# A two-layer graph network: first and last attention steps reordered on every engine, with a second tile for the last transposes

### What is the reference?

```python
# first layer
x = layernorm(x + relu((adj @ x) @ W.T + b))
# second layer
q, k, v = x @ Wq.T + bq, x @ Wk.T + bk, x @ Wv.T + bv
a = q @ k.T / sqrt(256) + adj + adj
x = layernorm(x + softmax(a, axis=-1) @ v)
```

### Which lines change?

The middle steps keep their order. In the first step PE computes all scores of tile 1 ahead of the first `attend`, ACT starts the exponentials of tile 0 ahead of the HI parts of v, DVE adds the last adjacency chunks and takes the maximum earlier, and SP loads an adjacency chunk ahead of one store of z and another ahead of a deal. In the last two steps PE computes the last score chunks ahead of the products of tile 30, so that eight products follow one another; DVE adds the last adjacency chunks ahead of some LO parts; POOL makes all LO parts of tile 31 ahead of the normalisation of tile 30 (`finish`). For tile 31 the odd chunks are transposed into `pT_last`, which lies in slot 0 of the adjacency ring, so that a transpose waits for the LO parts of two chunks before.

```diff
+    pT_last = [pT, at("pT_last", [P, CT, P], F32, R_WORK + 44 * KB)]
     adj_ring = at("adj_ring", [P, AR, SCW], F32, R_WORK + 44 * KB)
...
             store_z(GROUPS // 2 - 1, 0)
-            store_z(GROUPS // 2 - 1, 1)
             for c in range(AR, SC):
                 sp.wait_ge(s_ready, c - AR + 1)
                 load_adj(0, c)
+                if c == AR:
+                    store_z(GROUPS // 2 - 1, 1)
...
-                deal(t, slot, 2)
+                if not first:
+                    deal(t, slot, 2)
                 if ahead >= 1:
                     sp.wait_ge(s_ready, SC * (t + 1) + 2)
                     load_adj(t + 1, 3)
+                if first:
+                    deal(t, slot, 2)
...
-            feed(0, 0, False)
+            feed(0, 0, False, first=True)
```

On PE (the general `step` only loses its branches for the first and the last step):

```diff
+            def first_step():
+
+                score(0, 1, 0)
+                pe.wait_ge(zv_ready, 4 * (GROUPS - 1) + HALVES)
+                project_v(GROUPS // 2 - 1, 1, False, o_bank)
+                for c in range(1, SC):
+                    score(0, 1, c)
+                pe.wait_ge(zv_ready, 4 * GROUPS)
+                attend(0, 0, 0)
+                move_sums(0, 0)
+                attend(0, 0, 1)
+
+            def last_steps(i):
+
+                score(i, 1, 0)
+                attend(i - 1, 1, 2)
+                score(i, 1, 1)
+                score(i, 1, 2)
+                attend(i - 1, 1, 3)
+                score(i, 1, 3)
+                move_sums(2 * i, 0)
+                for c in range(SC):
+                    attend(i, 0, c)
+                move_sums(2 * i + 1, 1)
+                for c in range(SC):
+                    attend(i, 1, c)
...
-            step(TILES // 2 - 1, 0)
-            step(TILES // 2 - 1, 1, last=True)
-            attend(TILES // 2 - 1, 1, 2)
-            attend(TILES // 2 - 1, 1, 3)
+            last_steps(TILES // 2 - 1)
```

On ACT:

```diff
-            v_hi(GROUPS // 2 - 1, 1, o_bank)
-            step(0, 0, first=True)
+            for c in range(SC):
+                exp(0, 0, c)
+                if c == 1:
+                    v_hi(GROUPS // 2 - 1, 1, o_bank)
+            for c in range(HC - PP):
+                pT_hi_part(0, c)
             step(1, 1)
...
+            step(TILES - 2, 0)
+            exp(TILES - 1, 1, 0)
             for c in range(HC - PP, HC):
-                pT_hi_part(TILES - 1, c)
+                pT_hi_part(TILES - 2, c)
+            for c in range(1, SC):
+                exp(TILES - 1, 1, c)
+            for c in range(HC):
+                pT_hi_part(TILES - 1, c, pT_last[c // PP % 2])
```

On DVE:

```diff
-            def transpose_p(t, c):
-
-                chunk_ready(dve, t if c else t - 1, (c - 1) % SC)
+            def transpose_p(t, c, turned=None, after=1):
+
+                chunk_ready(dve, t if c >= after else t - 1, (c - after) % SC)
...
+            def step(i, slot, before_last=False):
...
                 transpose_p(t, 1)
-                if not first:
-                    residual(*behind)
-                    residual_stats(*behind)
+                if before_last:
+                    add_adj(*ahead, 2)
+                residual(*behind)
+                residual_stats(*behind)
                 pT_lo(t, 1)
-                if not last:
+                if not before_last:
                     add_adj(*ahead, 2)
                 transpose_p(t, 2)
-                pT_lo(t, 2)
-                if not last:
-                    add_adj(*ahead, 3)
-                    whole_max(t + 1, 1 - slot)
+                if not before_last:
+                    pT_lo(t, 2)
+                add_adj(*ahead, 3)
+                whole_max(t + 1, 1 - slot)
+                if before_last:
+                    pT_lo(t, 2)
                 invert_sum(t, slot)
                 transpose_p(t, 3)
+
+            def first_step():
+
+                add_adj(0, 1, 0)
+                for pair in range(2):
+                    v_lo(GROUPS // 2 - 1, 1, pair, o_bank)
+                add_adj(0, 1, 1)
+                transpose_p(0, 0)
+                pT_lo(0, 0)
+                add_adj(0, 1, 2)
+                transpose_p(0, 1)
+                add_adj(0, 1, 3)
+                whole_max(1, 1)
+                pT_lo(0, 1)
+                transpose_p(0, 2)
+                pT_lo(0, 2)
+                invert_sum(0, 0)
+                transpose_p(0, 3)
+
+            def last_step(i):
+
+                t = 2 * i + 1
+                pT_lo(t - 1, 3)
+                transpose_p(t, 0)
+                transpose_p(t, 1, pT_last[1], after=2)
+                pT_lo(t, 0)
+                pT_lo(t, 1, pT_last[1])
+                transpose_p(t, 2, after=2)
+                residual(i, 0)
+                residual_stats(i, 0)
+                pT_lo(t, 2)
+                transpose_p(t, 3, pT_last[1], after=2)
+                invert_sum(t, 1)
+                pT_lo(t, 3, pT_last[1])
```

On POOL:

```diff
-            with pool.Fori(2, TILES // 2) as i:
+            with pool.Fori(2, TILES // 2 - 1) as i:
...
+            pieces(TILES - 2)
+            finish(TILES // 2 - 2, 1, True)
+            pT_lo(TILES - 2, 3)
+            for c in range(SC):
+                pT_lo(TILES - 1, c, pT_last[c % 2])
+            finish(TILES // 2 - 1, 0, True)
```

More of the change, by code:

```diff
@@ L363, in deal, with feed @@
                                  scores[:, slot, c * SCW + a * AW:c * SCW + (a + 1) * AW]).then_inc(p_dealt[c], 16)
-            def feed(i, slot, again, ahead=2):
+            def feed(i, slot, again, ahead=2, first=False):
                 t = 2 * i + slot
@@ L584, in _, with step @@
                       ).then_inc(c_moved, 1)
-            def step(i, slot, first=False, last=False):
+            def step(i, slot):
                 t = 2 * i + slot
                 behind, ahead = (i - 1 + slot, 1 - slot), (i + slot, 1 - slot)
-                if not last:
[L591 to L596, removed]
-                if not last:
[L598 to L602, removed]
+                score(*ahead, 0)
+                attend(*behind, 2)
+                score(*ahead, 1)
+                attend(*behind, 3)
                 move_sums(t, slot)
-                if not last:
-                    score(*ahead, 2)
+                score(*ahead, 2)
                 attend(i, slot, 0)
-                if not last:
-                    score(*ahead, 3)
+                score(*ahead, 3)
                 attend(i, slot, 1)
-            step(0, 0, first=True)
+            def first_step():
[21 more added lines that the diff above has]
+                    attend(i, 1, c)
+            first_step()
             step(0, 1)
@@ L725, in exp, with pT_hi_part, step @@
                                accum_out=row_sum_of[:, slot, c:c + 1]).then_inc(p_ready, 1)
-            def pT_hi_part(t, c):
+            def pT_hi_part(t, c, turned=None):
                 act.wait_ge(pT_raw, SC * t + c // PP + 1)
                 need(act, pv_done, HC * t + c - 3)
-                act.activation(pT_split[:, c % 4, HI], pT[:, c % PP * GT:(c % PP + 1) * GT],
+                turned = turned or pT
+                act.activation(pT_split[:, c % 4, HI], turned[:, c % PP * GT:(c % PP + 1) * GT],
                                ACT.Copy).then_inc(pT_hi, 1)
-            def step(t, slot, first=False):
+            def step(t, slot):
                 exp(t, slot, 0)
-                if not first:
[L737 to L745, removed]
-                    pT_hi_part(t, c)
-            v_hi(GROUPS // 2 - 1, 1, o_bank)
-            step(0, 0, first=True)
+                for c in range(HC - PP, HC):
+                    pT_hi_part(t - 1, c)
+                for c in range(1, SC):
+                    exp(t, slot, c)
+                for c in range(HC - PP):
+                    pT_hi_part(t, c)
+            for c in range(SC):
+                exp(0, 0, c)
+                if c == 1:
+                    v_hi(GROUPS // 2 - 1, 1, o_bank)
+            for c in range(HC - PP):
+                pT_hi_part(0, c)
             step(1, 1)
-            with act.Fori(1, TILES // 2) as i:
+            with act.Fori(1, TILES // 2 - 1) as i:
                 step(2 * i, 0)
                 step(2 * i + 1, 1)
+            step(TILES - 2, 0)
+            exp(TILES - 1, 1, 0)
             for c in range(HC - PP, HC):
-                pT_hi_part(TILES - 1, c)
+                pT_hi_part(TILES - 2, c)
+            for c in range(1, SC):
+                exp(TILES - 1, 1, c)
+            for c in range(HC):
+                pT_hi_part(TILES - 1, c, pT_last[c // PP % 2])
         @block.vector
@@ L923, in whole_max, with pT_lo @@
                 dve.tensor_tensor(exp_bias[:, slot, :], c, row_max[:, :], ALU.subtract).then_inc(max_ready, 1)
-            def transpose_p(t, c):
-                chunk_ready(dve, t if c else t - 1, (c - 1) % SC)
+            def transpose_p(t, c, turned=None, after=1):
+                chunk_ready(dve, t if c >= after else t - 1, (c - after) % SC)
```

(34 more changed lines are left out.)

### What did one profiled run look like?

One profiled execution on the slowest core, in us unless ns is written; L12 is line 12 of the kernel. 1 busy time (PEld: TensorE's weight loads), 2 busy tenths in 40 slices (PEclk: granted clock), 3 DMA queues, 4 the chain that ended last, 5 costly groups with the idle time before them and its releaser, 6 DMA issues.

```text
span 1214.3 us, 22281 instructions
## 1 busy us (share of the span) xinstructions
PE 1180.9 (97%) x6266; PEld 1005.7 (83%) x6266; DVE 810.3 (67%) x1384; ACT 497.0 (41%) x741; POOL 599.9 (49%) x1086
## 2 busy tenths in 40 slices
PE   7999999999999998999999999999999999999985
PEld 7888888888888886888888888888888888888874
DVE  6666566566555684767767767767767767767654
ACT  6533333333432672343343343343343343343441
POOL 0277777777777520243444444444444444443443
PEclk9999999999999999999999999999999999999997
DMA  7666666666664587989888889888888889788872
GB/s 261 217 214 217 232 213 217 227 219 216 229 220 152 170 249 184 205 206 212 204 204 214 204 211 211 200 213 215 194 219 216 191 216 214 199 215 215 199 157 42
DMA packets 153000, 249.33 MB, mean 205 GB/s; under 512 B 16560, under 2 KB 111536, under 8 KB 152976
## 3 DMA queue, kind: packets, MB, share of 16 engines
q1 hardware_dynamic: 148416, 236.58, 73.5%
q0 software_dynamic: 4560, 12.46, 3.2%
HBM read 160.89 MB, written 20.97 MB: 150 GB/s over the span
## 4 chain that ended last, share of the span: by engine, by line
issue 35%; PE 35%; POOL 19%; DVE 4%; ACT 3%; DMA 2%; POOLq 2%; SPq 1%; ACTq 0%; DVEq 0%
PE o_bank L465 20%; PE o_bank L467 10%; POOL pT_split L1113 9%; POOL normed L1059 3%; POOL newton_a L1046 2%; POOL newton_a L1048 1%; POOL rstd L1054 1%; POOL newton_a L1051 1%; PE s_pair L405 1%; ACT z_raw L689 1%; PE s_pair L407 1%; DMA dealt<-scores 1%; PE s_pair L406 1%; DVE pT L929 1%; DVE scores L908 1%
## 5 line engine op out<-in xcount | busy, mean ns | idle before, releaser
L572 PE MATMUL o_bank<-rhs_split,pT_split 128*128 128x512 f32 x1024 | 367.2, 397 | 13.0 <-POOL pT_split L1113 7.8
L465 PE MATMUL o_bank<-rhs_split,a_split 128*128 128x512 f32 x1024 | 362.1, 399 | 0.0
L1113 POOL TENSOR_TENSOR pT_split<-pT,pT_split 128x512 fp32r<-128x512 f32 x128 | 165.7, 1294 | 380.1 <-ACT pT_split L730 379.2
L574 PE MATMUL o_bank<-rhs_split,pT_split 128*128 128x256 f32 x1024 | 289.3, 282 | 0.0
L467 PE MATMUL o_bank<-rhs_split,a_split 128*128 128x256 f32 x1024 | 287.6, 281 | 0.0
L730 ACT ACTIVATE pT_split<-pT 128x512 fp32r<-128x512 f32 x256 | 147.8, 625 | 328.5 <-DVE pT L929 318.2
L572 PEld LDWEIGHTS o_bank<-rhs_split,pT_split 128*128 128x128 f32 x1024 | 194.4, 190 | 59.8 <-POOL pT_split L1113 15.2
L465 PEld LDWEIGHTS o_bank<-rhs_split,a_split 128*128 128x128 f32 x1024 | 192.4, 188 | 47.8
L657 ACT ACTIVATE a_split<-a_raw 128x1024 fp32r<-128x1024 f32 x128 | 135.6, 1062 | 212.1 <-DMA a_raw<-in_adjT 166.9
L778 DVE TENSOR_TENSOR pT_split<-pT,pT_split 128x512 fp32r<-128x512 f32 x128 | 132.8, 1038 | 125.6 <-ACT pT_split L730 125.6
L929 DVE STREAM_TRANSPOSE pT<-dealt 128x1024 f32<-128x1024 f32 x128 | 158.9, 1242 | 76.0 <-DMA dealt<-scores 75.3
(11 more groups left out here) (107 smaller groups left out, 1070.7 us busy)
## 6 DMA issues: line engine op xcount, KB each, us to landing
a_raw<-in_adjT SPq DMA_DIRECT2D x128, 512.0 KB, 5.9
adj_ring<-in_adj SPq DMA_DIRECT2D x128, 512.0 KB, 5.2
dealt<-scores SPq DMA_DIRECT2D x512, 128.0 KB, 4.0
z_scratch<-z_stage SPq DMA_DIRECT2D x32, 256.0 KB, 3.2
z_tile<-z_scratch SPq DMA_DIRECT2D x32, 256.0 KB, 3.8
x_raw<-in_xT SPq DMA_DIRECT2D x8, 512.0 KB, 4.4
resid<-in_x SPq DMA_DIRECT2D x32, 128.0 KB, 2.3
x_scratch<-normed POOLq DMA_DIRECT2D x32, 128.0 KB, 2.1
```

Source lines behind the costliest of these rows:

```text
L465: pe.matmul(o_bank[slot][:, :], a_split[:, slot, c, HI, cols], rhs_split[:, jt, :, :], start=(jt == 0), stop=False)
L572: pe.matmul(o_bank[slot][:, :], pT_split[:, piece % 4, HI, k, :], rhs_split[:, jt, :, :], start=(jt == 0), stop=False)
L574: done = pe.matmul(o_bank[slot][:, D:2 * D], pT_split[:, piece % 4, LO, k, :], rhs_split[:, jt, HI, :], start=False, stop=(jt == TILES - 1))
L1113: pool.tensor_tensor(pT_split[:, PP * c % 4, LO], pT[:, 0:GT], pT_split[:, PP * c % 4, HI].bitcast(F32), ALU.subtract).then_inc(pT_lo_pool, 1)
```

### How fast was the old version?

| what | before |
| --- | --- |
| median of 3 runs (lowest to highest) | 1218.45 us (1215.74 to 1219.79) |
| the profiled execution's own time | 1215.99 us |
| its span in the trace | 1214.3 us |
| PE busy | 1180.9 us, 97% of the span |
| DVE, POOL, ACT busy | 810.3, 599.9, 497.0 us (67%, 49%, 41%) |
| mean granted clock of PE | 0.991 |
| `attend`, lines 572 and 574, 1024 matmuls each | mean 397 and 282 ns |

### What did the forecast say?

PE, 97% busy, was taken to bound the kernel, with gains only at the two ends of the attention: about 2.5 us in the first step plus 7.5 us in the last two, 10 us off 1218.45 us, giving 1208 us (range 1201 to 1215).

### What happened to the run time?

Faster: a run takes 0.69% less time than it did.

| what | before | changed |
| --- | --- | --- |
| median of 7 runs (lowest to highest) | 1216.95 us (1213.44 to 1219.79) | 1210.14 us (1203.28 to 1211.90) |
| ratio to before, 95% interval | | 0.9931 [0.9903, 0.9958] |
| the profiled execution's own time | 1215.99 us | 1211.37 us |
| its span in the trace | 1214.3 us | 1209.7 us |

The changed kernel is 0.7% faster. Its seven runs fall into three of 1203 to 1207 us and four of 1210 to 1212 us; the trace is of one of the four, and what made the three faster no trace shows. From the page of the changed kernel: the span, the busy times, and the shares of the chain that ended last.

What follows compares the result with a forecast made beforehand.

Steps and rivals of the forecast that it cites:

- waits of 2.46 and 1.41 us: First step: PE's waits for the exponentials (2.46 us) and for the first LO part (1.41 us); both were to go.
- 5 and 3 us less 1 us: Last two steps: about 5 us of waits and some 3 us of slow clock won, about 1 us lost at the last normalisation.
- The term of the last steps: Last two steps: fewer PE waits and less slow clock, less a later normalisation of tile 30; net about 7.5 us.
- the first: Last two steps: PE's wait of 4.38 us, forecast to stay because POOL normalises tile 29 ahead of its LO part.
- the second: Last two steps: PE's wait of 2.89 us, forecast to shrink to about 1 us with the second transpose tile.
- the third: Last two steps: PE's wait of 3.23 us, with POOL late at the last LO part behind a normalisation; forecast to go.
- the clock: Last two steps: granted clock averaging 0.75 over 20 us, worth about 5 us; some 3 us forecast to be won back.
- the hold-up of the last normalisation by POOL: End of the last steps: the normalisation of tile 30, now late, may hold the last one up by about 1 us.
- The term of the first step: First step of the attention: two PE waits go, one of about 2 us opens; net gain about 2.5 us.
- The wait behind the exponentials: First step: PE's wait of 2.46 us for exponentials that ACT starts behind the parts of v; forecast to go.
- the new wait before the second: First step: about 2 us before PE's second product, as DVE makes chunk 1's LO part behind two adjacency chunks.
- The way to lose that the prediction named: Last steps: eight products outrun their feeders, old-size waits before each chunk at half clock; not faster, about 1222 us.

### Why was the prediction right in its sum and not in its terms?

The forecast was 1208 us, 10 us less than the 1218.45 us known then, and the changed kernel took 1210.14 us against 1216.95 us, 6.8 us less. That it came so near is partly luck: errors of opposite sign cancelled, as the terms show. The terms also do not follow from their own parts: waits of 2.46 and 1.41 us less a new one of 2 us make 1.9 us, put at 2.5, and 5 and 3 us less 1 us make 7 us, put at 7.5.

- **Main cause.** In the traces the gain is made in the last two steps, and more than half of it is given back behind the last store. From the first score of tile 29 to the end of the last product PE took 103.40 us before and 92.73 and 94.15 us in two traces of the changed kernel, 9 to 11 us less. Then 5.7 us go to the closing drain of POOL, the instruction at the end of its queue, for which all engines wait; the span became 4.6 us shorter. PE's waits in these steps fell from 11.4 to 5.0 and 5.4 us (before, 0.35, 4.38, 0.52, 2.89 and 3.23 us; in the first trace 3.53, 0.21, 0.52 and 0.72 us), and the same matmuls took 4.3 and 3.3 us less, which goes with the clock: the granted clock over the whole stretch rose from 0.93 to 0.98 and 0.96, and the last product, at half clock for most of it before, took 3.07 instead of 4.61 us.
- **The term of the last steps** was put at 7.5 us. Which waits would stay, shrink and go was right: the first stayed, since POOL still normalises tile 29 ahead of its LO part, at 3.53 and 4.30 us in the two traces (forecast: unchanged at 4.38); the second, forecast at about 1 us, went, with at most 0.52 us before its neighbours; the third went but for 0.7 us. Mis-sized were the clock, 3 us where 3.3 to 4.3 us came, and the hold-up of the last normalisation by POOL, 1 us where there was none: POOL had finished tile 30 at 1198.8 us, and DVE needed it at 1199.84 us.
- **The term of the first step** was put at 2.5 us, and PE did not win it there. PE needed 38.84 us from the first score of tile 0 to that of tile 2 before, and 39.13 and 40.04 us with the change. The wait behind the exponentials went, as forecast, but the first product still waited 1.00 us, and the new wait before the second, forecast at 2 us, was 3.67 us, with DVE held for 1.63 us by a late adjacency chunk. The waits add up to about as much as before, 4.7 and 5.6 us in the two traces against 5.1 us, in which 1.20 us count that the forecast had overlooked. The clock does not tell the two orders apart: from 470 to 500 us it was 0.94 or 0.89, and each order was traced at both.
- **What stays open** is what the new first step is worth. With the first step alone put back, and the last steps and the drain as in the changed kernel, the ratio was 0.9985 [0.9973, 0.9997] against 0.9931 [0.9903, 0.9958] and, on another chip, 0.9948 [0.9934, 0.9961] for the changed kernel; on the chip where the first step was put back, a kernel with the new first step and only POOL's old order put back had 0.9951 [0.9934, 0.9968]. By these ratios the last steps alone brought about 2 us, and more of the gain hangs on the first step's order than the traces show. The trace without it has 2 us more in the middle steps, but the kernel before, with the same first step, has not.
- **What the forecast left out** is the end of the program. It has no term for it, as though the end went on following the last store by the 2.2 us seen before. But POOL's closing drain takes 7.83 us from the moment that its queue has nothing left to do. It was hidden before; the change moved POOL's normalisation and store of tile 30 to the very end and PE's end forward, POOL waits another 2.8 us behind that normalisation until its store has landed, and the drain came to stand alone for 5.7 us of the span. This is shown: with that normalisation moved to DVE, into an idle stretch of 3.42 us, and its store to SP, the program ended 2.2 us after the last store again and the ratio fell to 0.9903 [0.9888, 0.9918], beside 0.9948 [0.9934, 0.9961] for the changed kernel on the same chip. With the store alone moved to SP, POOL's drain, now right behind the normalisation, still ended last, and the program ended 5.0 us after the issue of the last store.
- **The same seen the other way.** With POOL's old order put back a wait of 4.62 us on PE returned and the last store came 5.7 to 7.7 us later, yet the ratio, 0.9951 [0.9934, 0.9968], was that of the changed kernel. POOL's order takes a real wait off PE, but POOL then ends so late that its drain gives all of it back, as far as the ratios can tell.

The way to lose that the prediction named, products that outrun their feeders with waits of the old size before every chunk, did not come about: of the waits in the last steps only the first is over 1 us.

### What carries over to other kernels?

In all seven traces the program ended 0.2 us after the later of two things: SP was through behind the last store, or POOL had drained. When the end of the compute is pulled forward, look at the closing instructions of every queue, and give the engine with the longest drain its last work early, even if another engine has to take over a small operation. A wait that goes from one place in an order of work is only won if the waits of the stretch as a whole have become less. And a change in two places is best tried one place at a time: here the kernel with the new first step and the old last steps, which was not run, would tell what the first step brings by itself.

### What did the runs show of the hardware that was not expected?

POOL's closing drain took 7.83 us in the five traces in which POOL was already idle when it began. In the two where POOL's last operation was still running it was recorded as 8.88 and 8.89 us, and ended 7.8 us behind that operation. Whether that work was a store, a normalisation or a LO part made no difference, nor did it matter if POOL's last store was 2 or 20 us back. ACT's drain took 0.9 to 1.1 us, DVE's 0.45 us and PE's 3.0 to 4.6 us, and each ended within 0.1 us of its engine's last operation. At the start of the program, where POOL only sets a few constants, its drain took 0.18 us. What POOL does in the 7.8 us no run here shows. The Trainium skill (VectorE: DVE Perf Modes, "The DRAIN you can't avoid") says that the drains which the runtime puts before and after a program take about 12 ns each, on all five engines. Whether it means the drains seen here, which carry lines of this kernel, no run shows; SP's, at 7 ns, and the 7 to 10 ns of the opening drains on PE, ACT, DVE and SP are of that size, and POOL's are not.
